# Regrouping the rows between two inverse transform stages through DRAM in place of TensorE transposes

## The chip, the cores and the metric

The kernel runs on the 8 cores of one Trainium2 chip. Every core runs the same program on six images: four on which a small decision (the gate) rests, and then the two that it owns and writes out. No core talks to another. The time is the device time in microseconds (us) of the slowest core. Each core has TensorE (PE, matrix products), VectorE (DVE), ScalarE (ACT) and GpSimd (POOL), which run their own queues in order and meet at semaphores, and SyncE (SP), which here issues all DMAs. SBUF is the on-chip memory of 128 partitions, PSUM the accumulators of PE in 8 banks, DRAM the memory outside.

## The reference

Two blocks follow each other on images of 32x32 pixels and 384 channels; each normalises its input, computes and adds the result to the input. The first, cut to what matters here:

```python
h = star_scale * jnp.maximum(jnp.einsum('bhwc,cm->bhwm', x, w_pw1), 0.0) ** 2 + star_bias
f = jnp.fft.rfft2(h, axes=(1, 2), norm='ortho')      # 32 x 17 frequencies, 768 channels
...                                                  # two small complex layers on blocks of 96 channels,
fc = (o2r + 1j * o2i).reshape(B, H, Wf, MED)         # then softshrink
y = jnp.fft.irfft2(fc, s=(H, W), axes=(1, 2), norm='ortho')
y = y + bias
return jnp.einsum('bhwm,mc->bhwc', y, w_pw2)
```

The second block is a small convolution whose resized variants are mixed by the gate. The change touches only the inverse transform of the first.

## The kernel before

Since the last product works on channels and the inverse transform on pixels, the kernel multiplies by w_pw2 first, on the spectrum. `pw2` leaves eight tiles of a spectrum, 128 partitions (two frequencies, real and imaginary part, 32 rows of the column transform) by 384 channels: `pw2_out` (DVE, L1112) copies each from PSUM to `spectrum_out[i]` and adds a bias. The inverse transform is then made of three stages on PE, by plain f32 matrix products with tables of cosines:

- The column stage, `inverse_cols` (PE L721, ACT L905): it takes 128 channels of a tile as weights and the table as the moving operand, so that the result stands with channels on the partitions. 6 steps of 4 matmuls, 24 in all, each step copied by ACT into `inv_rows`.
- The regrouping, `back` (PE L732): 8 steps of 3 transposes (products with the identity). After it the partitions of `regrouped[t]` hold 4 rows of the image with all their frequencies, the free dimension the channels. The odd steps are copied by ACT (L918), the even ones by DVE (L1116).
- The row stage, `inverse_rows` (PE L745), 6 steps of 4 matmuls; DVE adds each to the input (`residual`, L1124), which SP has loaded a second time (`x_again`).

Every engine's program is a hand-written order. `iteration(b)` does the forward half of image b, with the tail of image b-1 (its inverse stages) woven in: on PE first the column stage of b-1, then eight steps of `pw1` (first projection, L577 to L579, 9 matmuls each), then the transposes, then eight more `pw1` steps, after each of the first six of which stand one forward `transform` (L588) and one step of the row stage. ACT makes the relu of each `pw1` step (L900), POOL squares it (L1483), DVE adds and subtracts neighbours (`fold_rows`, L1052 and L1054). The first `transform` waits for the first eight of these (`hid_ready`). `pw1` has two PSUM banks, so that PE is at most two steps ahead of ACT. After the `pw1` steps come the two small layers and `pw2`. Iterations 1 to 5 carry the tail of images 0 to 4; the tail of image 5 stands by itself after the loop.

SP's queue has per iteration: the moves of the spectrum (L514), the load of the next input (`x_front`), moves of pieces (L522), and at the end the second load of the image (`x_again`, L507), once the normalisation has read it.

Of the kernel before, what the change touches and what calls it, by code (L numbers as in the profile page):

```python
# [6 lines left out]
F32 = mybir.dt.float32  # L7
F32R = mybir.dt.float32r
ALU = mybir.AluOpType
ACT = mybir.ActivationFunctionType  # L10
# [4 lines left out]
B, H, W, C = 16, 32, 32, 384  # L15
TOK = H * W
HALF_TOK = TOK // 2
NT = TOK // P
RT = P // W
KC = C // P  # L20
# [156 lines left out]
def build(nc, x, w_pw1, star, mlp1_in, mlp2_in, w_pw2, c1w, c1b, clw, clb, c2, gate_w, gate_b, tables, stencils, out, at):  # L177
    with ExitStack() as ctx:
# [3 lines left out]
        def sem(name):  # L182
            return ctx.enter_context(nc.semaphore(name))
# [56 lines left out]
        xn = [mid[:, :, :, :].rearrange("p s a n -> p (s a n)")[:, 0:TOK], spec_flat[:, XN_1:XN_1 + TOK]]  # L240
        mix_flat = mix[:, :, :, :, :].rearrange("p k f r n -> p (k f r n)")
        rows_flat = mix[:, 2:, :, :, :].rearrange("p k f r n -> p (k f r n)")[:, 0:HT * 8 * H * 4]
        inv_rows = rows_flat.rearrange("p (k h q c) -> p k h q c", k=KC, h=H, q=8)

        folds = [mix_flat[:, HT * MIX_TILE + g * 4 * 2 * NFOLD:][:, 0:4 * 2 * NFOLD].rearrange("p (a n) -> p a n", a=4)
# [15 lines left out]
        def table(name, rows_=P):  # L261
            return tab[0:rows_, at[name][0]:at[name][1]]
# [69 lines left out]
        pw2_ps, pw2_sb = sem("pw2_ps"), sem("pw2_sb")  # L332
        inv_ps, inv_sb = sem("inv_ps"), sem("inv_sb")
        back_ps, back_sb = sem("back_ps"), [sem("back_sb_even"), sem("back_sb_odd")]
        pix_ps, x1_ready = sem("pix_ps"), sem("x1_ready")
        bn2, mv2, gm2_ps, gv2_ps = sem("bn2"), sem("mv2"), sem("gm2_ps"), sem("gv2_ps")
        chain2, var2, rstd2, x1n_ready = sem("chain2"), sem("var2"), sem("rstd2"), sem("x1n_ready")
# [14 lines left out]
        def ge(eng, s, count):  # L352
            if count > 0:
                eng.wait_ge(s, count)
# [114 lines left out]
        def _(sp):  # L469
# [35 lines left out]
            def load(b, to, done):  # L505
                for k in range(KC):
                    sp.dma_start(to[:, k], x[b, :, k]).then_inc(done, 16)  # L507
# [17 lines left out]
            for b in range(NI):  # L525
                more = b < NI - 1
                if b == 0:
                    sp.wait_ge(xn_whole, KC)
                    load(1, xin, x_front)
                    sp.wait_ge(pw1_ps, 2 * NT)  # L530
                    sp.dma_start(w_pw2_in, w_pw2).then_inc(w_pw2_loaded, 16)
                for tile in range(HT + 1):
                    move_spectrum(b, tile)
                if more and b > 0:
                    sp.wait_ge(bn2, 2 * KC * b)
                    load(b + 1, xin, x_front)
                for tile in range(HT + 1, 2 * HT):
                    move_spectrum(b, tile)
                if not more:
                    load(b, x_last, x_again)  # L540
                for m in range(2):
                    move_last(b, m)
                if more:
                    sp.wait_ge(xn_whole, KC * (b + 2))
                    load(b, xin, x_again)
            sp.wait_ge(pw2_ps, NP2 * NI)
            sp.dma_start(c2_in, c2).then_inc(c2_loaded, 16)
            for j in range(OWN):
# [7 lines left out]
        def _(pe):  # L556
# [133 lines left out]
            def pw2(b):  # L690
# [16 lines left out]
                pw2_half(b, 3, 0)  # L707
                pw2_half(b, 3, 1)

            def inverse_cols(b, n):  # L710

                k, half = cols_at(n)
                if n in (0, KC):
                    pe.wait_ge(pw2_sb, NP2 * b + (NP2 - 1, NP2)[n // KC])
                if n >= 4:
                    pe.wait_ge(inv_sb, 2 * KC * b + n - 3)
                o = tail_of("cols", n)
                ch = slice(k * P, (k + 1) * P)
                for q in range(4):
                    i = 4 * half + q  # L720
                    t = mm(o[:, q * P:(q + 1) * P], spectrum_out[i][:, ch], table("col_inv0" if i == 0 else "col_inv"),  # L721
                           start=True, stop=True)
                t.then_inc(inv_ps, 1)

            def back(b, t):

                if t == 0:
                    pe.wait_ge(inv_sb, 2 * KC * (b + 1))
                elif t >= 4:
                    pe.wait_ge(back_sb[t % 2], NT // 2 * b + (t - 4) // 2 + 1)  # L730
                for k in range(KC):
                    i = tr(tail_of("back", t)[:, k * P:(k + 1) * P],  # L732
                           inv_rows[:, k, RT * t:RT * (t + 1)].rearrange("p h q c -> p (h q c)"), ident)
                i.then_inc(back_ps, 1)

            def inverse_rows(b, n):

                k, half = divmod(n, 2)
                if n == 0:
                    pe.wait_ge(back_sb[0], NT // 2 * (b + 1))  # L740
                    pe.wait_ge(back_sb[1], NT // 2 * (b + 1))
                if n >= 4:
                    pe.wait_ge(x1_ready, 2 * KC * b + n - 3)
                for j in range(4):
                    i = mm(tail_of("pixels", n)[:, j * P:(j + 1) * P], regrouped[4 * half + j][:, k * P:(k + 1) * P],  # L745
                           table("row_inv"), start=True, stop=True)
                i.then_inc(pix_ps, 1)
# [59 lines left out]

            def iteration(b):
                tail, more, own = b > 0, b < NI - 1, b - 1 - NGATE
                for n in range(2 * KC) if tail else ():  # L810
                    inverse_cols(b - 1, n)
                for n in range(NT):
                    pw1(b, n)
                    if not tail and n == 2:
# [1 line left out]
                        mm(bank[4][:, 0:2], ones[0:1, :], star_sb, start=True, stop=True).then_inc(setup_pe, 1)  # L816
                        pe.wait_ge(stencils_in, 16 * 2)
                        stencil_weights(range(E))
                for t in range(NT) if tail else ():
                    back(b - 1, t)  # L820
                for n in range(NT, 2 * NT):
                    pw1(b, n)
                    if (b, n) == (0, NT):
# [70 lines left out]
        def _(act):  # L894
            fn = nc.scalar.activation

            def relu(b, n):
                m, t = divmod(n, NT)
                act.wait_ge(pw1_ps, 2 * NT * b + n + 1)
                fn(hid_m[m][:, t, :], front_bank[n % 2][:, 0:HM], ACT.Relu).then_inc(relu_sb, 1)  # L900

            def inverse_cols(b, n):
                k, half = cols_at(n)
                act.wait_ge(inv_ps, 2 * KC * b + n + 1)
                fn(inv_rows[:, k, :, 4 * half:4 * half + 4, :].rearrange("p h q c -> p q h c"),  # L905
                   tail_of("cols", n)[:, :].rearrange("p (q h c) -> p q h c", q=4, c=4), ACT.Copy).then_inc(inv_sb, 1)

# [6 lines left out]
                   ACT.Copy).then_inc(copy_sb, 1)  # L914

            def back(b, t):
                act.wait_ge(back_ps, NT * b + t + 1)
                fn(regrouped[t], tail_of("back", t)[:, 0:C], ACT.Copy).then_inc(back_sb[t % 2], 1)  # L918

            def hidden(b, u, i):  # L920
# [60 lines left out]

            def iteration(b):
                tail, more, own = b > 0, b < NI - 1, b - 1 - NGATE
                for n in range(2 * KC) if tail else ():
                    inverse_cols(b - 1, n)
                for n in range(NT):
                    relu(b, n)
                for t in range(1, NT, 2) if tail else ():
                    back(b - 1, t)
                for n in range(NT, 2 * NT):  # L990
                    relu(b, n)
                    for group in groups_beside(n):
# [50 lines left out]
        def _(dve):  # L1043
# [68 lines left out]
                v.tensor_tensor(spectrum_out[i], pw2_bank[i][:, 0:C], twice_bias[:, i == 0], ALU.add).then_inc(pw2_sb, 1)  # L1112

            def back(b, t):
                dve.wait_ge(back_ps, NT * b + t + 1)
                v.tensor_copy(regrouped[t], tail_of("back", t)[:, 0:C]).then_inc(back_sb[t % 2], 1)  # L1116

            def residual(b, n):
# [204 lines left out]
            def iteration(b):  # L1323
                tail, more, own = b > 0, b < NI - 1, b - 1 - NGATE
                for n in range(1, NT - 1, 2):
                    fold_rows(b, n)
                    if not tail and n == 1:
                        setup()
                for t in range(0, NT, 2) if tail else ():
                    back(b - 1, t)  # L1330
                fold_rows(b, NT - 1)
                for n in range(NT, 2 * NT):
                    for tile, parity in groups_beside(n):
# [273 lines left out]
```

## Time and profile before

| | us |
|---|---|
| median of 3 runs | 867.19 (867.14 to 867.3) |
| the profiled execution | 867.7 |
| its span on the slowest core (core 2) | 865.9 |
| spans of the eight cores | 860.3 to 865.9 |

| engine | busy us | share of the span |
|---|---|---|
| PE | 795.8 | 92% |
| DVE | 593.7 | 69% |
| POOL | 388.8 | 45% |
| ACT | 317.1 | 37% |

The profile is of one execution, by the hardware profiler, on the slowest core. The rows are groups or single instructions: the line of the kernel, the engine, the operation, what it writes and reads. The busy share is a mean over all stages; what an instruction is worth is seen in the timeline of the stage in which it stands, from what each engine waits for there.

### The profile page before, as it was taken

Reading aid. Unit: us, or ns where it says so; the run is one execution under the profiler, and the core shown is the slowest. Engines: PE = TensorE matmul, PEld = TensorE weight load, DVE = VectorE, ACT = ScalarE, POOL = GpSimd, SP = SyncE. Lnnn points to the kernel's source line nnn. Section 1 sums busy time; section 2 is a strip of 40 time slices with the busy share of each in tenths; the row PEclk is TensorE's granted clock in tenths of the full one; section 3 lists DMA queues with packets and bytes.
Section 4 is the critical chain, followed back from the end, with each engine's and each line's share of the span. In section 5 each row is a group of like instructions: output and inputs, shape, how many; then the busy total and the mean of one; then the engine's idle time right before and its main releaser. Section 6 shows DMA issues by size and latency. Waiting matters only on the chain.

```text
span 865.9 us, 13789 instructions; the slowest of 8 cores (860.3 to 865.9 us)
## 1 busy us (share of the span) xinstructions
PE 795.8 (92%) x5114; PEld 688.0 (79%) x5114; DVE 593.7 (69%) x1439; ACT 317.1 (37%) x639; POOL 388.8 (45%) x554
## 2 busy tenths in 40 slices
PE   0899989999999999999999999999996999987986
PEld 0787659998779997779997779997786997765953
DVE  5667775467977377869377878388876377973364
ACT  2344441434452334432425443425430334442112
POOL 3347555146564246563346453346462246563000
PEclk9998998999999999999999999999997999988988
DMA  8502100200300201201102102003100200300003
GB/s 236 99 11 77 33 7 14 73 7 14 104 15 16 73 7 48 72 17 28 57 14 86 34 18 77 1 14 93 27 21 0 74 7 20 98 20 10 8 0 145
DMA packets 20150, 38.45 MB, mean 44 GB/s; under 512 B 8532, under 2 KB 9748, under 8 KB 19956
## 3 DMA queue, kind: packets, MB, share of 16 engines
q1 hardware_dynamic: 20084, 37.58, 15.4%
q8 instruction: 41, 0.67, 0.3%
q14 instruction: 25, 0.20, 0.1%
HBM read 24.39 MB, written 3.15 MB: 32 GB/s over the span
## 4 chain that ended last, share of the span: by engine, by line
PE 68%; DVE 20%; POOL 5%; ACT 3%; issue 2%; DMA 1%; SPq 0%; DVEq 0%; ACTq 0%; POOLq 0%
PE bank L588 6%; PE bank L608 6%; PE bank L577 6%; PE bank L578 6%; PE bank L579 5%; PE bank L672 4%; PE bank L618 4%; PE bank L673 4%; PE bank L674 4%; PE bank L721 4%; PE bank L651 4%; PE bank L745 3%; PE bank L638 2%; DVE stat L1129 2%; DVE xn_lo L1176 2%
## 5 line engine op out<-in xcount | busy, mean ns | idle before, releaser
L1483 POOL TENSOR_TENSOR hid<-hid 128x384 f32<-128x384 f32 x96 | 85.6, 892 | 205.2 <-ACT hid L900 205.2
L1498 POOL TENSOR_TENSOR mid_lo<-mid,mid_hi 128x288 fp32r<-128x288 f32 (+1 forms) x144 | 113.7, 794 | 130.4 <-ACT mid_hi L928 127.9
L672 PE MATMUL bank<-w_pw_hi,mix_hi 128*128 128x384 f32 x288 | 105.2, 365 | 18.6 <-POOL mix_lo L1505 10.1
L577 PE MATMUL bank<-w_pw_hi,xn_hi 128*128 128x384 f32 x288 | 102.3, 355 | 9.3 <-DVE xn_lo L1176 9.3
L1505 POOL TENSOR_TENSOR mix_lo<-mix_soft,mix_hi 128x512 fp32r<-128x512 f32 x72 | 90.1, 1288 | 42.6 <-ACT mix_hi L939 42.6
L673 PE MATMUL bank<-w_pw_lo,mix_hi 128*128 128x384 f32 x288 | 101.2, 351 | 0.0
L674 PE MATMUL bank<-w_pw_hi,mix_lo 128*128 128x384 f32 x288 | 101.2, 351 | 0.0
L608 PE MATMUL bank<-spec,w 96*128 96x288 f32 (+1 forms) x384 | 100.1, 404 | 0.0
L578 PE MATMUL bank<-w_pw_lo,xn_hi 128*128 128x384 f32 x288 | 97.6, 339 | 0.0
L579 PE MATMUL bank<-w_pw_hi,xn_lo 128*128 128x384 f32 x288 | 97.4, 338 | 0.0
L900 ACT ACTIVATE hid<-bank 128x384 f32<-128x384 f32 x96 | 47.1, 491 | 131.8 <-PE bank L579 131.8
L588 PEld LDWEIGHTS bank<-tab,hid 128*128 128x128 f32 x576 | 75.0, 192 | 22.0 <-issue 16.0
L588 PE MATMUL bank<-tab,hid 128*128 128x136 f32 x576 | 83.4, 288 | 9.6 <-DVE mix L1064 6.9
L1052 DVE TENSOR_TENSOR hid<-hid 128x384 f32<-128x384 f32 x48 | 28.1, 585 | 86.4 <-POOL hid L1483 86.4
L608 PEld LDWEIGHTS bank<-spec,w 96*128 96x128 f32 x384 | 70.6, 192 | 16.0 <-issue 4.2
L672 PEld LDWEIGHTS bank<-w_pw_hi,mix_hi 128*128 128x128 f32 x288 | 57.4, 199 | 25.5 <-issue 8.7
L926 ACT ACTIVATE mid<-bank,bias1x 128x288 f32<-128x288 f32 (+1 forms) x96 | 46.8, 488 | 81.9 <-PE bank L608 81.9
L1091 DVE SCALAR_TENSOR_TENSOR mix_soft<-bank,below_at,mix_soft 96x288 f32<-96x288 f32 (+1 forms) x144 | 71.6, 497 | 5.1
L1087 DVE SCALAR_TENSOR_TENSOR mix_soft<-bank,bias,spec 96x288 f32<-96x288 f32 (+1 forms) x144 | 70.4, 489 | 3.5 <-PE bank L651 3.4
L928 ACT ACTIVATE mid_hi<-mid 128x288 fp32r<-128x288 f32 (+1 forms) x144 | 62.1, 431 | 4.6
L577 PEld LDWEIGHTS bank<-w_pw_hi,xn_hi 128*128 128x128 f32 x288 | 54.9, 191 | 10.4 <-DVE xn_lo L1176 10.3
L638 PE MATMUL bank<-mid_hi,w2x_hi 128*96 128x288 f32 (+1 forms) x192 | 59.6, 310 | 3.5 <-POOL mid_lo L1498 2.0
(182 smaller groups left out, 1641.0 us busy)
## 6 DMA issues: line engine op xcount, KB each, us to landing
xin<-in_x SPq DMA_DIRECT2D x33, 512.0 KB, 5.1
spec<-spec SPq DMA_DIRECT2D x36, 136.0 KB, 2.3
mix_soft<-spec SPq DMA_DIRECT2D x36, 72.0 KB, 2.0
mix_soft<-spec SPq DMA_DIRECT2D x36, 64.0 KB, 2.0
x_last<-in_x SPq DMA_DIRECT2D x3, 512.0 KB, 5.0
out<-xin SPq DMA_DIRECT2D x6, 256.0 KB, 2.3
out<-x_last SPq DMA_DIRECT2D x6, 256.0 KB, 2.4
hid<-in_w_pw SPq DMA_DIRECT2D x3, 384.0 KB, 9.6
```

The lines of the kernel that those rows point to most:

```text
L577: mm(o, hi, w_pw1_hi[:, k, cols], start=(k == 0), stop=False)
L578: mm(o, hi, w_pw1_lo[:, k, cols], start=False, stop=False)
L579: i = mm(o, xn_lo[:, k, t], w_pw1_hi[:, k, cols], start=False, stop=(k == KC - 1))
L588: i = mm(col_bank[t // 2][:, t % 2 * 2 * NFOLD:(t % 2 + 1) * 2 * NFOLD], hid_m[m][:, 2 * t + 1 - parity, j * P:(j + 1) * P], fold_table_sb ...
L608: t = mm(o, w1_of[r][:, kb, 0:P], spec[:, slot(kb), r, lo:hi], start=(r == 0), stop=(r == 1))
L638: mm(o, w2x_hi[:, kb, cols], upper, start=True, stop=False)
L672: mm(o, hi, w_pw2_hi[:, k, :], start=(k == 0), stop=False)
L673: mm(o, hi, w_pw2_lo[:, k, :], start=False, stop=False)
L674: t = mm(o, lo, w_pw2_hi[:, k, :], start=False, stop=(k == 2 * HT - 1))
L1483: g.tensor_tensor(r, r, r, ALU.mult).then_inc(square_sb, 1)
L1498: g.tensor_tensor(mid_lo[at_], mid[at_], mid_hi[u // 4][at_], ALU.subtract).then_inc(mid_lo_sb, 1)
L1505: g.tensor_tensor(kept_of(mix_lo[tile], half), kept_of(mix_soft[tile], half), kept_of(mix_hi[:, tile], half), ALU.subtract).then_inc(mix_s ...
```

## The change

The tail of images 0 to 4 gets another column stage and no transposes; the last image keeps the old path.

- The operands of the column stage change places: the table is now the weights, the tile of the spectrum the moving operand (`columns`, 8 matmuls of 384 columns). The result stands with row h and 4 numbers of a tile on the partitions, and the channels in the free dimension. It waits for `max(j + 1, 5)` outputs of `pw2_out`, because it uses PSUM banks that these read.
- ACT copies each of the eight results to `cols_out`, which lies in the memory that `inv_rows` had.
- SP stores each to a DRAM tensor `by_row` (128 rows of 1536 bytes, 192 KB), waits for all eight stores, and loads it back in eight DMAs of 128 rows into `regrouped[t]`, grouped by image row.
- PE's transposes and the copies of ACT and DVE behind them go. The row stage waits for the eight loads (`regrouped_in`).
- ACT waits for the stores (`cols_stored`) before it makes the ninth relu of the iteration, since what it writes next lies in the memory of `cols_out`.

```diff
+        cols_out = rows_flat.rearrange("p (i c) -> p i c", c=C)
+        by_row = nc.dram_tensor("by_row", (H, NP2, 4, C), F32, kind="Internal").ap()
...
                 if more:
                     sp.wait_ge(xn_whole, KC * (b + 2))
                     load(b, xin, x_again)
+                    for j, i in enumerate(OUT_ORDER):
+                        sp.wait_ge(cols_sb, NP2 * b + j + 1)
+                        sp.dma_start(by_row[:, i], cols_out[:, i, :]).then_inc(cols_stored, 16)
+                    sp.wait_ge(cols_stored, 16 * NP2 * (b + 1))
+                    for t in range(NT):
+                        sp.dma_start(regrouped[t], by_row[RT * t:RT * (t + 1)].rearrange("h i c n -> (h i c) n")).then_inc(regrouped_in, 16)
...
+            def columns(b, j):
+
+                i = OUT_ORDER[j]
+                pe.wait_ge(pw2_sb, NP2 * b + max(j + 1, 5))
+                if j >= 4:
+                    pe.wait_ge(cols_sb, NP2 * b + j - 3)
+                mm(tail_bank[j % 4][:, 0:C], table("col_inv0" if i == 0 else "col_inv"), spectrum_out[i],
+                   start=True, stop=True).then_inc(cols_ps, 1)
...
-                if n == 0:
-                    pe.wait_ge(back_sb[0], NT // 2 * (b + 1))
-                    pe.wait_ge(back_sb[1], NT // 2 * (b + 1))
+                if n == 0 and b < NI - 1:
+                    pe.wait_ge(regrouped_in, 16 * NT * (b + 1))
...
-                for n in range(2 * KC) if tail else ():
-                    inverse_cols(b - 1, n)
+                for j in range(NP2) if tail else ():
+                    columns(b - 1, j)
...
-                for t in range(NT) if tail else ():
-                    back(b - 1, t)
...
+            def columns(b, j):
+                act.wait_ge(cols_ps, NP2 * b + j + 1)
+                fn(cols_out[:, OUT_ORDER[j], :], tail_bank[j % 4][:, 0:C], ACT.Copy).then_inc(cols_sb, 1)
...
-                for t in range(1, NT, 2) if tail else ():
-                    back(b - 1, t)
+                ge(act, cols_stored, 16 * NP2 * b)
...
-                for t in range(0, NT, 2) if tail else ():
-                    back(b - 1, t)
```

The order on PE in the middle of `pw1`, before, with what each instruction waits for (`hid_ready`: the pairs of DVE are done). L732 are the transposes, L588 the first forward transform, L745 the row stage; between L732 and L588 stands one `pw1` step:

```order
L579 MATMUL bank<-w_pw_hi,xn_lo 128x384
L732 MATMUL bank<-tab,mix 128x128 [waits inv_sb]
L732 MATMUL bank<-tab,mix 128x128 x11
...
L577 MATMUL bank<-w_pw_hi,xn_hi 128x384 [waits relu_sb]
...
L588 MATMUL bank<-tab,hid 128x136 [waits fold_sb,hid_ready]
L588 MATMUL bank<-tab,hid 128x136 x3
L745 MATMUL bank<-tab,spec 128x128 [waits back_sb_odd,back_sb_even]
```

The same place on PE now, where L586 to L588 are `pw1`, L597 the transform and L765 the row stage:

```order
L588 MATMUL bank<-w_pw_hi,xn_lo 128x384
L586 MATMUL bank<-w_pw_hi,xn_hi 128x384 [waits relu_sb]
...
L597 MATMUL bank<-tab,hid 128x136 [waits fold_sb,hid_ready]
L597 MATMUL bank<-tab,hid 128x136 x3
L765 MATMUL bank<-tab,spec 128x128 [waits regrouped_in]
```

The transposes are gone, so the first transform stands one `pw1` step behind the eighth, and the row stage waits for DMAs.

The order on SP from the second load of the image to the next iteration's moves of the spectrum, before:

```order
L507 DMA xin<-in_x 128x1024 [waits xn_whole]
L507 DMA xin<-in_x 128x1024 x2
L514 DMA spec<-spec 32x1088 [waits spec_sb_odd,spec_sb_even] x4
```

and now:

```order
L510 DMA xin<-in_x 128x1024 [waits xn_whole]
L510 DMA xin<-in_x 128x1024 x2
L551 DMA by_row<-mix 32x4x384 [waits cols_sb] x8
L554 DMA spec<-by_row 128x384 [waits cols_stored]
L554 DMA spec<-by_row 128x384 x7
L517 DMA spec<-spec 32x1088 [waits spec_sb_odd,spec_sb_even] x4
```

Sixteen DMAs and nine waits stand between them.

## Rows read from the trace of the kernel before

**Rows 1.** The page's first line, PE's busy time, and the chain that ended last.
```profile
span 865.9 us, 13789 instructions; the slowest of 8 cores (860.3 to 865.9 us)
...
PE 795.8 (92%) x5114; PEld 688.0 (79%) x5114; DVE 593.7 (69%) x1439; ACT 317.1 (37%) x639; POOL 388.8 (45%) x554
...
PE 68%; DVE 20%; POOL 5%; ACT 3%; issue 2%; DMA 1%; SPq 0%; DVEq 0%; ACTq 0%; POOLq 0%
```

**Rows 2.** Timeline of PE, end of pw2 and column stage: start, length, instruction, count.
```profile
158.76 0.34 PE L673 MATMUL bank<-w_pw_lo,mix_hi 128*128 128x384 f32 x1
158.93 0.34 PE L674 MATMUL bank<-w_pw_hi,mix_lo 128*128 128x384 f32 x1
159.40 5.62 PE L721 MATMUL bank<-tab,spec 128*128 128x128 f32 x48
164.78 0.42 PE L577 MATMUL bank<-w_pw_hi,xn_hi 128*128 128x384 f32 x1
```

**Rows 3.** Timeline of PE from the transposes to the first row step.
```profile
177.35 2.78 PE L732 MATMUL bank<-tab,mix 128*128 128x128 f32 x24
179.88 0.42 PE L577 MATMUL bank<-w_pw_hi,xn_hi 128*128 128x384 f32 x1
...
181.52 1.18 PE L588 MATMUL bank<-tab,hid 128*128 128x136 f32 x8
182.54 1.05 PE L745 MATMUL bank<-tab,spec 128*128 128x128 f32 x8
```

**Rows 4.** Timeline of PE, plain f32 matmuls of 384 columns, and what follows them.
```profile
114.56 4.03 PE L661 MATMUL bank<-xn_place,bias_rows 128*128 128x384 f32 x12
118.52 0.36 PE L651 MATMUL bank<-mid_hi,w2y_hi 64*96 64x256 f32 x2
```

**Rows 5.** Timeline of DVE, the fifth and the last three outputs of pw2.
```profile
156.74 0.55 DVE L1112 TENSOR_TENSOR spec<-bank,twice_bias 128x384 f32<-128x384 f32 x1
...
158.34 1.53 DVE L1112 TENSOR_TENSOR spec<-bank,twice_bias 128x384 f32<-128x384 f32 x3
```

**Rows 6.** Timeline of ACT, a copy behind a transpose; brackets: idle before it, releaser.
```profile
178.20 0.49 ACT L918 ACTIVATE spec<-bank 128x384 f32<-128x384 f32 x1 [0.16 <-PE bank L732]
```

**Rows 7.** Timelines of POOL and DVE around the eighth square.
```profile
178.11 0.83 POOL L1483 TENSOR_TENSOR hid<-hid 128x384 f32<-128x384 f32 x1 [0.42 <-ACT hid L900]
...
177.87 2.52 DVE L1116 COPY spec<-bank 128x384 f32<-128x384 f32 x4 [0.87 <-PE bank L732]
180.31 0.55 DVE L1052 TENSOR_TENSOR hid<-hid 128x384 f32<-128x384 f32 x1
180.90 0.56 DVE L1054 SCALAR_TENSOR_TENSOR hid<-hid 128x384 f32<-128x384 f32 x1
```

**Rows 8.** Timeline of PE, two waits of image 0.
```profile
43.32 1.16 PE L588 MATMUL bank<-tab,hid 128*128 128x136 f32 x8 [1.20 <-DVE hid L1054]
...
127.48 0.41 PE L672 MATMUL bank<-w_pw_hi,mix_hi 128*128 128x384 f32 x1 [2.36 <-POOL mix_lo L1505]
```

**Rows 9.** Busy time by stretch; after the engines: PE's granted clock, DMA share, GB/s.
```profile
43.30:48.00 4.70, 4.68 (x31) 4.45 (x32) 2.94 (x10) 1.29 (x3) 1.43 (x2) 1.00 0.07 24
...
128.00:134.70 6.70, 6.39 (x21) 5.62 (x20) 0.78 (x2) 0.00 (x0) 5.51 (x5) 0.50 0.14 33
```

**Rows 10.** The page's DMA issues: count, KB each, median us to landing.
```profile
out<-x_last SPq DMA_DIRECT2D x6, 256.0 KB, 2.4
hid<-in_w_pw SPq DMA_DIRECT2D x3, 384.0 KB, 9.6
```

**Rows 11.** The input's tile from 150 to 175 us: SP's issues (ns), us to landing.
```profile
L507 SPq DMA_DIRECT2D xin<-in_x x3: 341/428/433, 155.7 to 156.6; - x3
...
DMA to landing us min/median/max: 3.9/4.8/5.6
```

**Rows 12.** Timeline of PE, the column stages of the next two images.
```profile
285.17 2.05 PE L721 MATMUL bank<-tab,spec 128*128 128x128 f32 x16
...
412.51 5.62 PE L721 MATMUL bank<-tab,spec 128*128 128x128 f32 x48
```

More of the change, by code:

```diff
@@ L334, in build @@
         back_ps, back_sb = sem("back_ps"), [sem("back_sb_even"), sem("back_sb_odd")]
+        cols_ps, cols_sb, cols_stored, regrouped_in = sem("cols_ps"), sem("cols_sb"), sem("cols_stored"), sem("regrouped_in")
         pix_ps, x1_ready = sem("pix_ps"), sem("x1_ready")
@@ L715, in inverse_cols @@
                 if n >= 4:
-                    pe.wait_ge(inv_sb, 2 * KC * b + n - 3)
+                    pe.wait_ge(inv_sb, n - 3)
                 o = tail_of("cols", n)
@@ L727, in back @@
                 if t == 0:
-                    pe.wait_ge(inv_sb, 2 * KC * (b + 1))
+                    pe.wait_ge(inv_sb, 2 * KC)
                 elif t >= 4:
-                    pe.wait_ge(back_sb[t % 2], NT // 2 * b + (t - 4) // 2 + 1)
+                    pe.wait_ge(back_sb[t % 2], (t - 4) // 2 + 1)
                 for k in range(KC):
@@ L738, in inverse_rows @@
                 k, half = divmod(n, 2)
-                if n == 0:
-                    pe.wait_ge(back_sb[0], NT // 2 * (b + 1))
-                    pe.wait_ge(back_sb[1], NT // 2 * (b + 1))
+                if n == 0 and b < NI - 1:
+                    pe.wait_ge(regrouped_in, 16 * NT * (b + 1))
+                if n == 0 and b == NI - 1:
+                    pe.wait_ge(back_sb[0], NT // 2)
+                    pe.wait_ge(back_sb[1], NT // 2)
                 if n >= 4:
@@ L900, in relu @@
                 fn(hid_m[m][:, t, :], front_bank[n % 2][:, 0:HM], ACT.Relu).then_inc(relu_sb, 1)
+            def columns(b, j):
+                act.wait_ge(cols_ps, NP2 * b + j + 1)
+                fn(cols_out[:, OUT_ORDER[j], :], tail_bank[j % 4][:, 0:C], ACT.Copy).then_inc(cols_sb, 1)
             def inverse_cols(b, n):
                 k, half = cols_at(n)
-                act.wait_ge(inv_ps, 2 * KC * b + n + 1)
+                act.wait_ge(inv_ps, n + 1)
                 fn(inv_rows[:, k, :, 4 * half:4 * half + 4, :].rearrange("p h q c -> p q h c"),
@@ L916, in back @@
             def back(b, t):
-                act.wait_ge(back_ps, NT * b + t + 1)
+                act.wait_ge(back_ps, t + 1)
                 fn(regrouped[t], tail_of("back", t)[:, 0:C], ACT.Copy).then_inc(back_sb[t % 2], 1)
@@ L983, in iteration @@
                 tail, more, own = b > 0, b < NI - 1, b - 1 - NGATE
-                for n in range(2 * KC) if tail else ():
-                    inverse_cols(b - 1, n)
+                for j in range(NP2) if tail else ():
+                    columns(b - 1, j)
                 for n in range(NT):
                     relu(b, n)
-                for t in range(1, NT, 2) if tail else ():
-                    back(b - 1, t)
+                ge(act, cols_stored, 16 * NP2 * b)
                 for n in range(NT, 2 * NT):
@@ L1114, in back @@
             def back(b, t):
-                dve.wait_ge(back_ps, NT * b + t + 1)
+                dve.wait_ge(back_ps, t + 1)
                 v.tensor_copy(regrouped[t], tail_of("back", t)[:, 0:C]).then_inc(back_sb[t % 2], 1)
```

## The prediction

> **What bounds the kernel now.** I read the share of busy time first, then the chain of work that ended last, then TensorE's own timeline around the stages that change. TensorE (PE) is busy 92% of the span and makes up 68% of the chain; VectorE (DVE) is next with 20% [rows 1]. So the question at each edit is whether PE has work at that moment, and what it waits for once that work is gone. The pattern of images 0 to 4 repeats, so I follow one boundary, that of iteration 1 (which finishes image 0), on core 2, the slowest. There PE runs without a gap from the last product of the second projection (158.93) through the column stage (L721, from 159.40), eight outputs of the first projection, the transposes (L732, 177.35), one more output (L577, 179.88), the first forward transform (L588, 181.52) and the first inverse row stage (L745, 182.54) [rows 2, 3]. What leaves PE's queue here comes off the time, unless PE then arrives before its data.
>
> **Column stage, operands exchanged.** Before, 24 matmuls with 128 moving columns take from 159.40 to 164.78, the start of the next L577: 5.38 us [rows 2]. Now 8 matmuls move 384 columns each: the same 3072 columns. Their price stands in the trace, since L661 is the same form (128x128 weights, 384 columns, plain f32): its group of 12 records starts at 114.56, the next line at 118.52 [rows 4]. A matmul of this kind leaves two records (48 for the 24 of L721), so those are 6 matmuls, 0.66 us each, and 8 take 5.28 us. The exchange itself thus saves 0.10 us; it is there so that the result comes out with the rows of the image on the partitions, ready for the DMA. The stage also begins sooner. L721 waited for the seventh output of the second projection (DVE L1112, in the group of three from 158.34); the new stage needs five to start, and the fifth is out at 157.29 [rows 5]. PE's own last product starts at 158.93 and occupies it for 0.17 us, as the step from 158.76 shows, so the stage starts at about 159.10 instead of 159.40: 0.30 us. The eighth output, at 159.87, is needed only by the eighth matmul, near 163.7. ScalarE (ACT) now makes 8 copies of 128x384 at 0.49 us, by its row for the same form [rows 6]; it keeps ahead of a matmul every 0.66 us. **Sum here: 0.40 us per image.**
>
> **Transposes.** 24 transposes go, 177.35 to 179.88: 2.53 us of PE [rows 3]. Their four copies on ACT (0.49 each) and four on DVE (2.52 in a row) go as well [rows 6, 7]. These ran beside PE's work and pay nothing directly.
>
> **What is late next.** The first forward transform of an image needs all eight relu outputs squared and paired. Before, GpSimd (POOL) had squared the eighth at 178.94, but DVE first had its copies, so the pairing (L1052, L1054) ran from 180.31 to 181.46, and PE arrived at 181.52 [rows 3, 7]. Now nothing stands between: the relu of the eighth output ends 0.16 + 0.49 us after PE is done with it (by the row of the like copy) [rows 6], POOL takes 0.83, DVE 0.55 and 0.56. PE has only one output (nine matmuls at the step of 0.17 of [rows 2], 1.56 us) to cover that. Image 0, which has no tail before it, shows exactly this order in the trace: PE waits 1.20 us for DVE L1054 at 43.32 [rows 8]. I take that wait for each of the five images. Gain per image: 0.40 + 2.53 - 1.20 = 1.73. By the other road, the first L577 of the second half starts at 176.95, 2.76 us pass until the transform as in image 0 (1.56 + 1.20), so it starts at 179.71 instead of 181.52: 1.81. I take 1.77. After this point every wait of PE is for something that itself hangs on PE's outputs, so the whole rest of the iteration moves with it. **Sum: 5 x 1.77 = 8.9 us**; the last image keeps its own path.
>
> **The round trip.** It has to be hidden. The last of the 8 column copies ends near 165.0 (last matmul from 163.7 to 164.4, latency, 0.49). SyncE (SP) issues a DMA in 0.34 to 0.43 us [rows 11]. A 256 KB store to DRAM lands in 2.4 us (median), the 512 KB loads in 3.9 to 5.6 us with three in flight [rows 10, 11]; ours are 192 KB with rows of 1536 bytes, which no row shows. Near end: stored at 165.0 + 0.34 + 2.4 = 167.7, eight loads issued in 2.7 us, landed 2.4 us later, 172.8. Far end: 0.43 + 5.6, then 8 x 0.43 + 5.6, landed at 180.1. PE needs them for the first row stage, at 182.54 - 1.8 = 180.7. I take about 174, nearer to the stores of the like size, so 7 us are to spare, and even the far end just fits. ACT's new wait for the stores stands ahead of its ninth relu, which comes when PE has made the ninth output, near 178.6, with the relus of the second half and so PE queued behind it: 11 us to spare. On SP, whose queue is in order, the 8 stores and 8 loads stand behind the reload of the input (issued from 155.7 to 156.6) [rows 11] and ahead of the moves of the spectrum, which wait for folds made after the first transform; nothing there is late. The reload moves 1.5 MB and has landed by 162.6 (156.6 + 0.4 + 5.6), so it overlaps only the first stores.
>
> **Rivals.**
> (a) *The round trip is late.* It would show as PE at the first row stage waiting for a DMA. Break even is when it lands 1.77 us after 180.7, that is 17.5 us after the last column copy. The worst row of the trace is the loads of 384 KB at the start, 9.6 us to landing with many behind each other [rows 10]. At that price for both halves it lands at 165.0 + 0.4 + 9.6 + 3.4 + 9.6 = 188.0, 7.3 us late, so 5.5 us lost per image: 867.2 + 27.7 = 895. Against it: those transfers stood in a queue full of tables, here it is nearly empty. Chance 5%. In its extreme form the sixteen DMAs don't overlap at all, each taking its own landing time of 2.4 us: 38.4 us, landed at 203.4, 22.7 late, 20.9 lost per image, 972 us. Against that stand the reloads: three of 512 KB, issued within 1.3 us, all land within 5.6 us of their issue [rows 11]. Chance 1%. The Trainium skill, "DMA: Bandwidth & Descriptors", section "Anatomy of one DMA", speaks for a high price: each DMA has a fixed cost of about 2 us beside bytes over 436 GB/s, so by an estimate from it one of 192 KB costs 2.45 us, and sixteen added up 39 us against the 8 to 15 us that I count for both halves together. The reloads in the trace do not add up in this way.
> (b) *The new wait brings the clock down.* After the wait of 2.36 us at 127.48 [rows 8] the granted clock is 0.50 (1.2 GHz) from 128 to 134.7, where PE is busy 6.4 us and would have needed 3.2 [rows 9]. If the same followed each new wait, 1.77 - 3.2 per image gives 874.4. Against it: the wait of 1.20 us at 43.32 lies between dense stretches and the clock stays 1.00 (2.4 GHz) behind it [rows 8, 9], on the other cores too. Chance 5%.
> (c) *The clock moves the end.* The cores differ by 5.6 us in the same program [rows 1]: core 2 takes 127.34 us from one column stage to the next (285.17 to 412.51) where another image takes 125.77 (159.40 to 285.17) [rows 2, 12]; in between its clock was down for some 3 us. A shift of 9 us changes which small waits bring it down. I allow 3 us either way around the forecast, and this is the main width of the range; one dip more or less on the slowest core is 1.6 us. A run of such dips that eats the gain (866.5) I give 5%.
> (d) *The pairing isn't late.* If the transform could start as soon as PE is there, the gain is 2.93 per image and the time 852.5. Against it stands the row of image 0. Chance 6%.
>
> **How the numbers follow.** The profiled execution took 867.7 with a span of 865.9, the median of the runs is 867.2. 867.7 - 8.9 = 858.8 for an execution like it, and 867.2 - 8.9 = 858.3 for the median, which I predict. The forecast with its clock scatter (855 to 862) has 78%, (a) 6, (b) 5, (c) 5, (d) 6. A measurement of this kernel can tell 0.2%, 1.7 us, so "same" is 865.5 to 868.9. Faster: 0.78 + 0.06 and a little of (a) and (b), where the loss is only part: 0.86. Same: (c) and the parts of (a) and (b) near break even: 0.06. Slower: 0.08. The range reaches to (d) and above the scatter: 852.5 to 863.5.
>
> **What would show it.** In the new profile: the column group on PE of 16 records per image, 5.3 us; no transposes but one group; PE idle before the first L597 of an image, 1.2 us, put down to DVE, six times in all with image 0; no idle put down to a DMA before the row stage; loads of the regrouped rows landed by 174 on this clock; from one column stage to the next 124.0 us instead of 125.8. Wrong would be the forecast if the DMA wait shows in it, if the clock falls behind the new waits, or if the time per image shrinks by something else than 1.8 us.

## The result and the profile after

| | before | after |
|---|---|---|
| median, us | 867.25 (867.14 to 867.82, 4 runs) | 856.43 (855.79 to 857.5, 4 runs) |
| ratio | | 0.9875, 95% interval 0.9863 to 0.9886 |
| spans of the eight cores, us | 860.3 to 865.9 | 845.5 to 855.3 |

The change brings 10.8 us; 8.9 were predicted (858.3). In some executions of these kernels the cores of one die, or of both, run some per cent longer at a lower granted clock; the ratios and the rows below leave them out. The page of the changed kernel, its first line and the engines' busy time:

```profile
span 855.3 us, 13299 instructions; the slowest of 8 cores (845.5 to 855.3 us)
...
PE 779.6 (91%) x4834; PEld 662.3 (77%) x4834; DVE 583.2 (68%) x1419; ACT 308.6 (36%) x629; POOL 389.5 (46%) x554
```

Beside [rows 1], PE has lost 280 matmul records and 16 us of busy time, but the span only 10.6 us: part of what was removed became waiting. A busy share that falls while the kernel gets faster says just that. The same boundary as before, in the timeline of PE on core 5, now the slowest (start, length, instruction, count; in brackets idle time and releaser):

```profile
159.25 0.34 PE L683 MATMUL bank<-w_pw_hi,mix_lo 128*128 128x384 f32 x1
159.42 5.32 PE L725 MATMUL bank<-spec,tab 128*128 128x384 f32 x16
164.28 0.63 PE L586 MATMUL bank<-w_pw_hi,xn_hi 128*128 128x384 f32 x1
164.75 0.34 PE L587 MATMUL bank<-w_pw_lo,xn_hi 128*128 128x384 f32 x1
...
178.44 0.34 PE L588 MATMUL bank<-w_pw_hi,xn_lo 128*128 128x384 f32 x1
179.89 1.19 PE L597 MATMUL bank<-tab,hid 128*128 128x136 f32 x8 [1.11 <-DVE hid L1075]
180.92 1.05 PE L765 MATMUL bank<-tab,spec 128*128 128x128 f32 x8
```

Against [rows 2, 3]: the column stage has 16 records and follows the last product (L683) by 0.17 us where L721 followed L674 by 0.47. The transposes are gone. The first transform (L597) now waits, and the row stage (L765) starts right behind it, with no bracket: the loads are there. The waits of PE summed up (us in total, times, longest), after:

```profile
PE bank L597 <- DVE hid L1075: 8.1, 7, 1.3
```

and before, on the same core:

```profile
PE bank L588 <- DVE hid L1054: 2.5, 2, 1.3
```

Five new waits of 5.6 us together, 1.1 each; no row names a DMA before the row stage. Both waits of before lie ahead of the first column stage, in image 0; the prediction counted one of them. What ends each of them stands in the timelines of POOL and of DVE:

```profile
177.83 0.83 POOL L1502 TENSOR_TENSOR hid<-hid 128x384 f32<-128x384 f32 x1 [0.42 <-ACT hid L918]
```
```profile
178.69 0.56 DVE L1073 TENSOR_TENSOR hid<-hid 128x384 f32<-128x384 f32 x1 [1.97 <-POOL hid L1502]
179.28 0.56 DVE L1075 SCALAR_TENSOR_TENSOR hid<-hid 128x384 f32<-128x384 f32 x1
```

DVE stands idle until the eighth square ends; before, four copies kept it from the pairs until 180.31 [rows 7]. The round trip in SP's timeline (start, time over all issues, count):

```profile
160.78 5.07 SPq L551 DMA_DIRECT2D by_row<-mix  x8
167.73 3.64 SPq L554 DMA_DIRECT2D spec<-by_row  x8
```

and when it ends, in busy time by stretch (PE, its weight loads, DVE, ACT, POOL, granted clock, DMA share, GB/s):

```profile
174.50:175.00 0.50, 0.50 (x5) 0.50 (x4) 0.00 (x0) 0.13 (x1) 0.29 (x1) 1.00 0.14 52
175.00:175.50 0.50, 0.50 (x5) 0.50 (x3) 0.00 (x0) 0.00 (x0) 0.50 (x1) 1.00 0.00 0
```

The traffic stops at about 175.0, and PE takes the first row step at 180.92, so 5.9 us are to spare here. That is one of 40 round trips. Read in the same way, in steps of 0.25 us on all cores and for all five images, the time to spare is 2.9 to 6.1 us, mostly about 5 us; core 5 in its first image is among the best.

Whole images, from one column stage to the next, in the same view on core 5. Before:

```profile
159.09:284.81 125.72, 122.56 (x832) 108.80 (x832) 91.14 (x227) 49.53 (x101) 61.88 (x90) 1.00 0.13 39
284.81:412.12 127.31, 124.11 (x832) 110.31 (x832) 91.14 (x227) 49.53 (x101) 61.83 (x90) 0.99 0.14 40
...
675.35:816.33 140.98, 131.74 (x841) 114.84 (x841) 82.99 (x209) 49.46 (x104) 63.20 (x89) 0.95 0.10 31
```

After:

```profile
159.42:283.23 123.81, 119.65 (x777) 103.95 (x777) 89.09 (x223) 47.89 (x99) 62.13 (x90) 1.00 0.21 66
283.23:407.04 123.81, 119.65 (x778) 103.96 (x777) 89.04 (x223) 47.88 (x99) 62.15 (x90) 1.00 0.20 62
...
666.12:806.32 140.20, 129.51 (x786) 110.34 (x785) 81.14 (x206) 47.81 (x102) 63.49 (x89) 0.95 0.18 53
```

An image at full clock takes 123.81 instead of 125.72 to 125.74: **1.93 us each**. The second image of before has a clock dip of 1.6 us that is gone on this core. The fourth gains 2.22 (137.49 before, 135.27 after), the fifth only 0.78. In the fifth the granted clock is down for as long in both kernels (0.95 over the interval), but less of that falls into PE's two long waits there, and PE waits 0.3 us longer for POOL; I did not take it apart further. So 5 x 1.93 = 9.6 of the 10.8 us are the change's own. The rest is put down to where the dips of the clock fall on the slowest core; that is argued and not shown.

Where such a dip lies, on core 3 of the changed kernel, whose second image has one (125.38 us): PE's timeline at the start of `pw2`, and the busy time behind it.

```profile
377.44 0.44 PE L681 MATMUL bank<-w_pw_hi,mix_hi 128*128 128x384 f32 x1 [0.38 <-POOL mix_lo L1524]
...
378.68 0.44 PE L681 MATMUL bank<-w_pw_hi,mix_hi 128*128 128x384 f32 x1 [0.45 <-POOL mix_lo L1524]
```
```profile
380.00:381.00 1.00, 1.00 (x4) 1.00 (x4) 0.00 (x0) 0.00 (x0) 1.00 (x1) 0.50 0.44 106
```

It follows small waits for POOL, some 97 us behind the column stage, at the same place as the dip in the second image of before (from 383.5 to 388). The same three waits (1.3 us together) stand in the intervals without a dip too, so they alone do not bring it. Nothing points at the new wait: of the first three intervals on eight cores 5 of 24 have a dip now, and 6 of 24 before.

### The profile page after: what moved, and what is told of

It reads as the page before. It is cut to its first block, busy times and chain, and to the rows that moved or that the text cites. A ratio compares the mean times of both kernels' runs of the same rounds, so it can differ in the third digit from the quotient of the medians.

```text
span 855.3 us, 13299 instructions; the slowest of 8 cores (845.5 to 855.3 us)
## 1 busy us (share of the span) xinstructions
PE 779.6 (91%) x4834; PEld 662.3 (77%) x4834; DVE 583.2 (68%) x1419; ACT 308.6 (36%) x629; POOL 389.5 (46%) x554
## 4 chain that ended last, share of the span: by engine, by line
PE 73%; DVE 15%; POOL 5%; ACT 3%; issue 2%; DMA 1%; SPq 0%; DVEq 0%; ACTq 0%; POOLq 0%
PE bank L597 7%; PE bank L681 6%; PE bank L617 6%; PE bank L682 6%; PE bank L683 6%; PE bank L586 5%; PE bank L588 5%; PE bank L587 5%; PE bank L627 4%; PE bank L660 4%; PE bank L765 3%; PE bank L725 3%; PE bank L647 3%; DVE stat L1150 2%; POOL mix_lo L1524 2%
## 5 line engine op out<-in xcount | busy, mean ns | idle before, releaser
L586 PE MATMUL bank<-w_pw_hi,xn_hi 128*128 128x384 f32 x288 | 102.9, 357 | 9.3 <-DVE xn_lo L1197 9.3
L683 PE MATMUL bank<-w_pw_hi,mix_lo 128*128 128x384 f32 x288 | 100.3, 348 | 0.0
L588 PE MATMUL bank<-w_pw_hi,xn_lo 128*128 128x384 f32 x288 | 97.5, 339 | 0.0
L597 PE MATMUL bank<-tab,hid 128*128 128x136 f32 x576 | 83.6, 289 | 15.0 <-DVE hid L1075 8.1
L597 PEld LDWEIGHTS bank<-tab,hid 128*128 128x128 f32 x576 | 75.1, 193 | 28.3 <-issue 15.9
L586 PEld LDWEIGHTS bank<-w_pw_hi,xn_hi 128*128 128x128 f32 x288 | 55.0, 191 | 11.0 <-DVE xn_lo L1197 10.3
```

The costliest lines, as they stand in the source:

```text
L586: mm(o, hi, w_pw1_hi[:, k, cols], start=(k == 0), stop=False)
L588: i = mm(o, xn_lo[:, k, t], w_pw1_hi[:, k, cols], start=False, stop=(k == KC - 1))
L597: i = mm(col_bank[t // 2][:, t % 2 * 2 * NFOLD:(t % 2 + 1) * 2 * NFOLD], hid_m[m][:, 2 * t + 1 - parity, j * P:(j + 1) * P], fold_table_sb ...
L683: t = mm(o, lo, w_pw2_hi[:, k, :], start=False, stop=(k == 2 * HT - 1))
```

## The experiments

They ran in two groups, each on one chip beside the kernel before, which took 866.69 us in the first (traffic left out, dead transposes, two further sets, two row steps first) and 868.07 in the second. The second group was laid out when the first had been measured, so the text on one further set refers to the run with two further sets, which stands behind it here. All start from the changed kernel. Time per image is that at full clock, 123.81 us in the changed kernel.

**The traffic left out.** The eight stores and eight loads go, and the row stage waits for ACT's copies; it then reads old data, so the result isn't the reference's.

```diff
-                    for j, i in enumerate(OUT_ORDER):
-                        sp.wait_ge(cols_sb, NP2 * b + j + 1)
-                        sp.dma_start(by_row[:, i], cols_out[:, i, :]).then_inc(cols_stored, 16)
-                    sp.wait_ge(cols_stored, 16 * NP2 * (b + 1))
-                    for t in range(NT):
-                        sp.dma_start(regrouped[t], ...).then_inc(regrouped_in, 16)
...
-                    pe.wait_ge(regrouped_in, 16 * NT * (b + 1))
+                    pe.wait_ge(cols_sb, NP2 * (b + 1))
...
-                ge(act, cols_stored, 16 * NP2 * b)
```

> The stores to DRAM and the loads back are left out, and PE's row stage waits for ACT's eight column copies alone; so it reads what the forward half left in that memory, and the result isn't the reference's. Theory A (the round trip is hidden and its traffic costs nothing): 123.8 us from one column stage to the next as in the changed kernel, 856.4 within 1.5 us. Theory B (3.1 MB of traffic per image slow the engines or the input's reload): over 0.3 us less per image, 854 or less.

Measured: 856.49, ratio 0.9871 (0.9853 to 0.9889), and 123.81 us per image. The changed kernel has 0.9875. So sixteen DMAs per image and the waits around them cost nothing that can be seen.

**Dead transposes.** The 24 transposes come back on PE alone; nobody reads them, and DVE and ACT copy nothing.

```diff
                 for n in range(NT, 2 * NT):
+                    if tail and n == NT:
+                        pe.wait_ge(cols_sb, NP2 * b)
+                        for t in range(NT):
+                            for k in range(KC):
+                                tr(tail_bank[t % 4][:, k * P:(k + 1) * P], cols_out[:, t, k * P:(k + 1) * P], ident)
                     pw1(b, n)
```

> The changed kernel with the 24 transposes put back on PE alone, at their old place; nobody reads them and nobody waits for them. Theory A (2.53 us of PE were freed, and the wait for the pairs took back 1.11): the wait goes and 1.4 us per image come back, 125.2 us per image, 856.4 + 7 = 863.5. Rival (the wait was there anyway and isn't a consequence): 2.5 us per image, 869.

Measured: 860.40, ratio 0.9933 (0.9913 to 0.9952); 125.05 us per image, 1.24 more, near the 1.4 of theory A and far from the rival's 2.5. PE's timeline on core 3:

```profile
173.51 2.78 PE L844 MATMUL bank<-tab,mix 128*128 128x128 f32 x24
176.05 0.42 PE L586 MATMUL bank<-w_pw_hi,xn_hi 128*128 128x384 f32 x1
...
177.51 0.34 PE L588 MATMUL bank<-w_pw_hi,xn_lo 128*128 128x384 f32 x1
177.69 1.09 PE L597 MATMUL bank<-tab,hid 128*128 128x136 f32 x8
```

and its waits:

```profile
PE bank L597 <- DVE hid L1080: 2.5, 2, 1.3
```

The transposes take their 2.5 us again, the transform follows 0.18 us behind L588 instead of 1.45, and the five waits are gone. The next line follows the transform after 0.92 us instead of 1.03, so starting it after a wait cost 0.11 us besides. So the transposes' 2.53 us were worth 1.24: the other half went into the wait for the pairs. This is shown by doing one thing alone.

**Start at seven.** The column stage starts after seven outputs of `pw2_out`, as it did before, not after five.

```diff
-                pe.wait_ge(pw2_sb, NP2 * b + max(j + 1, 5))
+                pe.wait_ge(pw2_sb, NP2 * b + max(j + 1, 7))
```

> The column stage waits for seven outputs of the second projection, as it did before the change, instead of five. Theory A: 0.30 us of PE per image come back, 124.1 us from one column stage to the next, 857.9. Rival (the earlier start is worth nothing): 123.8 us per image, 856.4.

Measured: 859.59, ratio 0.9902 (0.9878 to 0.9927); 124.21 us per image, 0.40 more. PE's timeline on core 3:

```profile
157.97 0.34 PE L683 MATMUL bank<-w_pw_hi,mix_lo 128*128 128x384 f32 x1
158.44 5.43 PE L725 MATMUL bank<-spec,tab 128*128 128x384 f32 x16
163.41 0.63 PE L586 MATMUL bank<-w_pw_hi,xn_hi 128*128 128x384 f32 x1
```

The start is 0.30 later (0.47 us behind L683, not 0.17), and the stage itself is 0.11 longer (4.97 to L586, not 4.86), though it does the same work. ACT's first copy starts 0.95 us behind the stage's start instead of 0.85, and the copies follow each other every 0.645 us in both, so the 0.1 us is lost at the first matmul, behind PE's wait. The early start is thus worth 0.40 per image; the ratios of the two kernels (0.9902 and 0.9875) have intervals that overlap, so this rests on the images.

**One further set of stores.** After the eight stores, `cols_out` is stored once more, to memory that nobody reads; SP waits for all of them before it loads, and ACT's wait counts them too.

```diff
...
-                    sp.wait_ge(cols_stored, 16 * NP2 * (b + 1))
+                    for r in range(1):
+                        for i in OUT_ORDER:
+                            sp.dma_start(unread[r][:, i], cols_out[:, i, :]).then_inc(cols_stored, 16)
+                    sp.wait_ge(cols_stored, 16 * NP2 * 2 * (b + 1))
...
-                ge(act, cols_stored, 16 * NP2 * b)
+                ge(act, cols_stored, 16 * NP2 * 2 * b)
```

> One further set of the eight stores instead of two. Theory A (only the landing counts): in the run with two sets the loads were issued from 179.0 and PE could go on at 186.6, 7.6 us later; with one set they should be issued from about 173.2 and be there at 180.8, where PE arrives: a wait of 0 to 0.4 us, 123.8 to 124.2 us per image, 856.4 to 858.4. Rival (the extra traffic of itself slows the rest): 1 us per image and more, above 861.

Measured: 871.75, ratio 1.0046 (1.0016 to 1.0076): a miss. SP's timeline on core 5:

```profile
158.81 5.13 SPq L552 DMA_DIRECT2D by_row<-mix  x8
163.97 5.07 SPq L555 DMA_DIRECT2D unread<-mix  x8
170.75 4.70 SPq L558 DMA_DIRECT2D spec<-by_row  x8
```

PE's timeline on that core, first and second image:

```profile
179.94 1.16 PE L769 MATMUL bank<-tab,spec 128*128 128x128 f32 x8 [0.83 <-DMA spec<-by_row]
...
305.37 2.08 PE L769 MATMUL bank<-tab,spec 128*128 128x128 f32 x8 [1.36 <-DMA spec<-by_row]
...
307.56 0.52 PE L591 MATMUL bank<-w_pw_lo,xn_hi 128*128 128x384 f32 x1
307.88 0.52 PE L592 MATMUL bank<-w_pw_hi,xn_lo 128*128 128x384 f32 x1
```

SP's eight loads of the first image (issue in ns, shortest, median, longest; us to landing):

```profile
L558 SPq DMA_DIRECT2D spec<-by_row x8: 337/429/1484, 170.8 to 175.0; - x8
...
DMA to landing us min/median/max: 3.4/4.2/4.9
```

From the first store to the first load are 11.94 us instead of 6.95, so the loads come 5.0 us later, and PE waits for them: 0.83 us in the first image, 1.36 in the second. What of the 5.0 us of the first image didn't show is its slack: 4.2 us, and not the 7 of the prediction nor the 5.9 read from the changed kernel. The round trip was slower as well: from the first load's issue to PE's start are 9.2 us, where the changed kernel's traffic was over after 7.3. One of the eight loads kept SP for 1.48 us instead of 0.43, and they landed in 4.2 us (median) instead of 3.6. The cores differ: of the first images core 0 waits 1.77 us for a load, core 4 0.25, and cores 6 and 7 not at all.

Behind the 1.36 us the row stage and what follows it run at the lower of the two clock levels (L591 to L592 in 0.32 us, not 0.17). Behind the 0.83 they do not. But the length of the wait does not decide it. PE waits for a load at the row stage 31 times in this run, and the granted clock falls to 0.50 within 2 us behind 19 of these waits, the shortest of 0.46 us, and stays at 1.00 behind 12, the longest of 2.14 us. So the lost time comes from the waits and from a clock that falls behind about six in ten of them. On core 5 the images take 124.9, 127.0 and 128.4 us, on core 7 123.9 to 124.3: the cores no longer agree, as they do in the changed kernel.

**Two further sets.** The same with two sets.

```diff
...
-                    sp.wait_ge(cols_stored, 16 * NP2 * (b + 1))
+                    for r in range(2):
+                        for i in OUT_ORDER:
+                            sp.dma_start(unread[r][:, i], cols_out[:, i, :]).then_inc(cols_stored, 16)
+                    sp.wait_ge(cols_stored, 16 * NP2 * 3 * (b + 1))
...
-                ge(act, cols_stored, 16 * NP2 * b)
+                ge(act, cols_stored, 16 * NP2 * 3 * b)
```

> Two further sets of the eight stores, to DRAM that nobody reads, stand between the stores and the loads, and everything that waited for the stores waits for these too. SP issues a store in 0.57 us, so the loads come 9.2 us later. Theory A (6.5 us were to spare): PE waits some 3 us for a DMA at the first row step, 126.6 us per image, 856.4 + 5 x 2.8 = 870.5. With rival (b), the clock falls behind such a wait: up to 3 us more per image, 885. Theory C (the round trip was at the edge already): 9.2 us per image, 902.

Measured: 899.07 (898.36 to 899.32), ratio 1.0371 (1.0354 to 1.0388). That is more than theory A gives, even with the clock falling (885), and near theory C (902), though its reason is not C's. The first three images on core 3 take 132.87, 131.13 and 132.21 us. SP's timeline:

```profile
160.42 5.06 SPq L552 DMA_DIRECT2D by_row<-mix  x8
165.53 11.59 SPq L555 DMA_DIRECT2D unread<-mix  x16
179.01 3.65 SPq L558 DMA_DIRECT2D spec<-by_row  x8
```

PE's timeline:

```profile
179.53 1.19 PE L601 MATMUL bank<-tab,hid 128*128 128x136 f32 x8 [1.11 <-DVE hid L1079]
186.60 2.08 PE L769 MATMUL bank<-tab,spec 128*128 128x128 f32 x8 [5.88 <-DMA spec<-by_row]
```

and the stretch around it:

```profile
185.00:191.00 6.00, 4.39 (x16) 4.40 (x17) 0.69 (x1) 0.00 (x0) 0.00 (x0) 0.50 0.09 32
```

The sixteen further stores took SP 11.6 us: fifteen of about 0.60 us, and one of 2.01. The loads come 11.6 us later than in the changed kernel (18.59 against 6.95 after the first store), where 9.2 were expected. 5.9 of that is PE's wait, so the slack here is 5.8 (4.7 to 5.3 us in the first image of cores 0 to 2). From the first load's issue to PE's start are 7.6 us here and 7.6 to 10.6 in the other images and cores of this die, so loads that come later are not always slower. The round trip was thus not at its edge, as theory C has it. The first image is 9.1 longer: 5.9 of wait and 3.2 of what follows it, with the granted clock at 0.50 (1.2 GHz). This is the price per image that rival (b) named, but behind a wait of 5.9 us, not behind one of 1.1.

**The last image too.** Image 5 takes the round trip as well, with nothing beside it. Shown is PE's part; SP's stores and loads, ACT's copies and the wait of the row stage change likewise, and the copies behind the transposes go.

```diff
             last = NI - 1
-            for n in range(2 * KC):
-                inverse_cols(last, n)
-            for t in range(NT):
-                back(last, t)
+            for j in range(NP2):
+                columns(last, j)
             for n in range(2 * KC):
                 inverse_rows(last, n)
...
```

> The last image too goes through DRAM, without transposes. Nothing lies beside its tail, so this shows the round trip's bare price: before, 9.7 us from its column stage to its row stage. Theory A: 5.2 us of matmuls, 0.6 for the last copy, 0.6 + 2.3 for the last store, then 7.6 from the first load to its row stage, 16.3 us; slower than the changed kernel by 6.6, 863.0, or a few us more if the clock falls in the wait. The images before it stay at 123.8 us. Rival (a round trip of 5 us or less): no slower than 857.

Measured: 868.82, ratio 1.0019 (0.9996 to 1.0042), 12.4 us above the changed kernel, where 6.6 were expected and a few us more if the clock fell. The images ahead keep their 123.8. PE's timeline on core 3:

```profile
804.30 5.32 PE L725 MATMUL bank<-spec,tab 128*128 128x384 f32 x16
822.57 8.54 PE L762 MATMUL bank<-tab,spec 128*128 128x128 f32 x48 [12.95 <-DMA spec<-by_row]
```

ACT's last copy ends at 810.15 (809.66 + 0.49), so the bare round trip is 12.4 us. In the changed kernel the last copy ends at 165.27 and the traffic 9.7 us later; at 12.4 it would still be 3.2 us ahead of the row stage (180.92). From column stage to row stage 18.3 us pass (16.3 were expected), where the transposes of the last image need 9.7 (806.32 to 816.04 on core 5). The row stage itself then runs at half clock for a part and takes 8.4 us to the next line (822.57 to 830.94), where it took 5.4 (816.04 to 821.47 on core 5). These are 8.6 and 2.9 us, 11.5 in all; the rest I did not trace. That the last image keeps its transposes is worth 12.4 us; that the bare round trip takes 12.4 us too is chance.

**Two row steps first.** What waits at the first transform is PE, and the row stage's data lie there by 175. So two row steps go ahead of that transform and cover the wait for the pairs; the later ones move up by one.

```diff
+                    if tail and n == NT:
+                        inverse_rows(b - 1, 0)
+                        inverse_rows(b - 1, 1)
                     for group in groups_beside(n):
                         transform(b, *group)
-                    if tail and n - NT < 2 * KC:
-                        inverse_rows(b - 1, n - NT)
+                    if tail and 0 < n - NT < 2 * KC - 1:
+                        inverse_rows(b - 1, n - NT + 1)
```

> Two steps of the row stage of the image before (8 matmuls, 1.8 us) stand ahead of the first forward transform, where PE waits 1.11 us for DVE's pairs; the later row steps move up by one. Theory A: the wait is covered, 122.7 us per image instead of 123.8, 856.4 - 5.5 = 850.9, give or take 2 for the clock. Rival: what follows the transform on ACT, DVE and POOL sets the pace, so PE waits the same 1.1 us later: 856.4.

Measured: **849.08**, ratio 0.9794 (0.9779 to 0.9808). It beats both kernels. PE's timeline on core 3, and its wait row:

```profile
177.60 0.34 PE L588 MATMUL bank<-w_pw_hi,xn_lo 128*128 128x384 f32 x1
177.78 1.95 PE L765 MATMUL bank<-tab,spec 128*128 128x128 f32 x16
179.56 1.09 PE L597 MATMUL bank<-tab,hid 128*128 128x136 f32 x8
```
```profile
PE bank L597 <- DVE hid L1078: 2.5, 2, 1.3
```

The new waits are gone, and none for a DMA takes their place, though the row stage now follows L588 by 0.18 us instead of 2.48. An image takes 122.92, 0.89 less; the wait was worth 1.1 to 1.3, so a little is given back in the steps behind, which I did not trace to one cause. That makes 5 x 0.89 = 4.5 of the 7.3 us against the changed kernel. The rest stays open. None of the 24 intervals (the first three on eight cores) has a clock dip, against 5 of 24 in the changed kernel; but its slowest cores, 5 and 6, have none of these five, so they are not what is gained on the slowest core. Between the two profiled executions (core 5 of the changed kernel, core 3 here) what goes beyond 0.89 per image lies ahead of the first column stage (0.8 us), in the fifth image (137.3 us, not 140.2) and behind it (1.7 us). The kernel with dead transposes has no wait at the transform either, and 2 dips.

## Why the prediction was right, and which terms were off

The direction, the mechanism and the range (852.5 to 863.5) held; the time was 1.9 us too high, and the time to spare of the round trip was over-read. Step by step, from the last product of `pw2` to the second matmul of `pw1` and around the transform. The two rows of before that this needs beside [rows 2, 3], on core 2:

```profile
165.04 0.33 PE L578 MATMUL bank<-w_pw_lo,xn_hi 128*128 128x384 f32 x1
...
180.14 0.33 PE L578 MATMUL bank<-w_pw_lo,xn_hi 128*128 128x384 f32 x1
```

| term, us per image | predicted | measured |
|---|---|---|
| start and column stage | 0.40 | 0.61: 158.93 to 165.04 before, 159.25 to 164.75 after |
| transposes | 2.53 | 2.62: L577 behind them is 0.09 longer as well (0.26 to 180.14, not 0.17) |
| new wait | 1.20 | 1.28: L588 to L597 in 1.45 us, not 0.17 (1.11 of it by the bracket) |
| sum | 1.73, taken as 1.77 | 1.95, and 1.93 from image to image |

- **Column stage.** This term was mis-sized: "The exchange itself thus saves 0.10 us" and "0.30 us" for the start. The start was right to the hundredth (0.47 to 0.17), but starting without a standstill also saves 0.1 at the first matmul, as the kernel that starts at seven shows (0.40 together). The exchange makes up the other 0.2: with the old start, from L683 to the second matmul of `pw1` are 5.91 us in that kernel and 6.11 before. The row that priced a matmul at 0.66 [rows 4] was a little dear: ACT's copies follow each other every 0.645 us here.
- **What is late next.** "I take that wait for each of the five images": seven waits put down to DVE, and not six as I had counted, since two were there before. The dead transposes show it from the other side. Rival (d), no wait at the transform, was false for this kernel; with two row steps first there is none, for another reason.
- **The round trip** was hidden: without its traffic the time is the same. The stores were in DRAM at 167.7, as the near end had it. The loads took 7.3 us from the first issue to the end of the traffic, not the 5.1 of the near end (issue 3.6 instead of 2.7, landing 3.6 in the median and up to 4.4 instead of 2.4), and since 174 was taken between the two ends, it came out 1 us early. The statement "7 us are to spare" failed in size: 5.9 on core 5, 2.9 to 6.1 over all cores and images, and the kernels with more stores agree with that (4.2 on core 5 with one set, 5.8 on core 3 with two). Rival (a) did not happen, but it was nearer than I argued: at one further set of stores the gain is gone. Its extreme form, DMAs that add up, is refuted: sixteen take 12.4 us bare, not 38. The Trainium skill, "DMA: Bandwidth & Descriptors", section "Anatomy of one DMA", gives a DMA issued by GpSimd a fixed cost of about 2 us. The 2.3 us of a 192 KB store agree with that, though SP issues it here, and the round trip shows that such times overlap and are not a price per DMA.
- **Clock.** Rival (b) is real as a mechanism (3.2 us behind a wait of 5.9), and did not follow the lone wait of 1.1 us: images of 123.8 us contain that wait and run at 1.00 throughout. Rival (c)'s scatter is the likely reason why 9.6 became 10.8: on the slowest core one dip of 1.6 us is gone, and part of it is given back in the fifth image. The profiles show where this lies, not why.

The working was right, then, in what it named and in its direction, and it was 0.16 us per image off (1.93 instead of 1.77), mostly in the column stage. Over five images that is 0.8 us; the other 1.1 us was not in the sum, and is put down to the clock. That the total came within 2 us is in part luck, for such a dip alone is worth 1.6 us.

## What to carry to other kernels

When work leaves the bounding engine just ahead of a meeting point, price the wait that is then left: half of 2.53 us came back as a wait for a pairing, and moving other ready work in front of that point (two row steps) won more than that wait. A regrouping through DRAM costs nothing where some 15 us of other work lie between the last copy ahead of its stores and its first reader, and 12 us where nothing does, so decide it for each place apart. Read the slack of a hidden transfer on every core and in every image, not in one place: one reading gave 5.9 us, all forty 2.9 to 6.1, and a delay of 5 us already cost the whole gain.

## What the runs showed of the hardware that I had not expected

- How long PE waited did not tell whether its clock fell. The wait of 1.11 us alone left the granted clock at 1.00 (123.81 us for a whole image). With one further set of stores, a second wait stands about 1 us behind it: the clock fell to 0.50 behind 19 of 31 of these, one of only 0.46 us among them, and stayed at 1.00 behind 12, among them waits of 1.55, 1.72 and 2.14 us. With two sets (waits of 4.8 to 7.7 us on cores 0 to 3) the images are 7 to 10 us longer.
- SP's time to issue a DMA of 192 KB is 0.43 us (median) for a load from DRAM and 0.58 for a store to it, also behind more stores (0.60). But a single issue took up to 2.3 us: in the run with one further set one load of the first image took 1.1 to 1.6 us on every core, in the changed kernel one of the fourth image 0.9 to 1.7. Why is open.
- Cores that run the same program on data of the same size differ by 10 us (845.5 to 855.3), with granted clocks of 0.984 and 0.970. In the kernel before it was 5.6 us [rows 1]. A single core's gain (14.8 us on core 0, 8.2 on core 3) says little about the change; the image at full clock says it to 0.03 us.
